# Third attention: sines and cosines in PSUM, last product of twelve steps on GpSimd, and another order of steps

**Profiler page.** One profiled execution on the slowest core, in us unless ns is written; L12 is line 12 of the kernel. 1 busy time (PEld: TensorE's weight loads), 2 busy tenths in 40 slices (PEclk: granted clock), 3 DMA queues, 4 the chain that ended last, 5 costly groups with the idle time before them and its releaser, 6 DMA issues.

```text
span 1047.6 us, 17726 instructions
## 1 busy us (share of the span) xinstructions
PE 857.2 (82%) x6440; PEld 493.9 (47%) x6440; DVE 761.8 (73%) x1826; ACT 446.8 (43%) x993; POOL 156.5 (15%) x182
## 2 busy tenths in 40 slices
PE   3677678799888889889776898899988688886996
PEld 1233234433556657457335376433355335552575
DVE  7886687786576782595487665776589895998575
ACT  1662763311322206316442512332278863898332
POOL 1362262210000202001242520000000000000000
PEclk8798698998989999899888999999995566657598
DMA  7100000000000000000000000000000000000000
GB/s 223 48 1 1 0 1 0 2 0 1 1 1 1 2 2 3 1 2 3 2 0 2 0 2 3 1 1 0 1 2 1 0 1 1 1 1 1 1 8 8
DMA packets 3000, 8.54 MB, mean 8 GB/s; under 512 B 1593, under 2 KB 1593, under 8 KB 2721
## 3 DMA queue, kind: packets, MB, share of 16 engines
q1 hardware_dynamic: 2914, 7.41, 2.4%
HBM read 7.08 MB, written 0.34 MB: 7 GB/s over the span
## 4 chain that ended last, share of the span: by engine, by line
PE 49%; DVE 25%; ACT 6%; issue 4%; POOL 1%; DVEq 0%; ACTq 0%; POOLq 0%
PE banks L1687 3%; PE banks L2759 3%; PE banks L2778 3%; PE banks L619 3%; DVE ffn_maxima L1911 2%; PE banks L1301 2%; PE banks L1971 2%; PE banks L1186 2%; PE banks L1845 1%; PE banks L2950 1%; DVE attn_low L3214 1%; PE banks L1529 1%; DVE attn_e L3232 1%; DVE attn_e L3241 1%; DVE xn L1120 1%
## 5 line engine op out<-in xcount | busy, mean ns | idle before, releaser
L599 POOL TENSOR_TENSOR sums<-sums,neg_half 82x4 f32<-82x4 f32 x44 | 44.8, 1029 | 543.4 <-DVE sums L556 543.4
L732 POOL TENSOR_TENSOR mamba_drive<-mamba_spread_b,mamba_dtx 128x328 f32<-128x328 f32 x64 | 56.6, 890 | 58.3 <-ACT mamba_spread_b L890 28.9
L1015 DVE TENSOR_TENSOR_SCAN mamba_state<-banks,mamba_drive 128x328 f32<-128x328 f32 x64 | 53.5, 836 | 12.1 <-ACT banks L898 5.9
L797 PE MATMUL banks<-mamba_prod,p_embed 128*128 128x328 f32 x128 | 50.5, 481 | 3.9 <-DVE mamba_y L1006 3.3
L1998 ACT ACTIVATE ffn_probs<-banks 82x984 f32<-82x984 f32 x32 | 30.6, 983 | 45.3 <-PE banks L1860 45.0
L619 PE MATMUL banks<-p_embed 128*32 128x256 f32 x168 | 46.4, 400 | 0.8 <-ACT mamba_hid L921 0.5
L1687 PE MATMUL banks<-low,xT 128*82 128x512 f32 x64 | 36.5, 711 | 10.4 <-issue 10.4
L2817 ACT ACTIVATE ffn2b_act<-banks 128x328 f32<-128x328 f32 (+1 forms) x44 | 19.4, 444 | 53.5 <-PE banks L2759 53.5
L1911 DVE TENSOR_REDUCE ffn_maxima<-banks 82x4 f32<-82x328 f32 x64 | 38.6, 660 | 3.8 <-PE banks L1872 3.3
L3329 ACT ACT_TABLE_LOAD x23 | 29.5, 1283 | 27.4 <-DVE ffn_z L1232 12.4
L890 ACT ACTIVATE mamba_spread_b<-banks 128x328 f32<-128x328 f32 x64 | 28.3, 442 | 30.0 <-PE banks L768 30.0
(11 more groups left out here) (438 smaller groups left out, 2311.9 us busy)
## 6 DMA issues: line engine op xcount, KB each, us to landing
p_rest<-p_rest_dram SPq DMA_DIRECT2D x1, 2476.0 KB
low<-p_low_rest_dram SPq DMA_DIRECT2D x1, 1524.5 KB
patches<-p_patches_dram SPq DMA_DIRECT2D x3, 288.0 KB, 3.8
p_pairs<-p_pairs_dram SPq DMA_DIRECT2D x1, 514.0 KB
p_scan<-p_scan_dram SPq DMA_DIRECT2D x1, 419.5 KB
p_narrow_rest<-p_narrow_rest_dram SPq DMA_DIRECT2D x1, 381.0 KB
h<-p_text_dram SPq DMA_DIRECT2D x2, 164.0 KB
out_dram<-h SPq DMA_DIRECT2D x4, 82.0 KB
```

The lines of the kernel that those rows point to most:

```text
L599: pool.tensor_tensor(sums, sums, half, ALU.pow).then_inc(rstd_ready, 1)
L732: pool.tensor_tensor(drive[:, q % 3, :], spread_b[:, q % 3, :], dtx[:, g, :], ALU.mult).then_inc(drive_ready, 1)
L797: pe.matmul(S[:, 0:COLS], w.ident[:, :], prod[:, q % 3, :], start=(q % QG == 0), stop=(q % QG == QG - 1)).then_inc(y_sum, 1)
L1015: dve.tensor_tensor_scan(state[:, q % 3, :], decay_bank(q), drive[:, q % 3, :], 0.0, ALU.mult, ALU.add).then_inc(scanned, 1)
```

**Timings so far.**

| | before |
|---|---|
| median of 3 runs | 1051.54 us |
| profiled execution | 1049.35 us, span 1047.6 us |
| busy over the span | PE 82%, DVE 73%, ACT 43%, POOL 15% |
| 832 to 870 us | PE 29.62, DVE 28.55, ACT 22.88, POOL 0.00 us busy; granted clock 0.63 |
| 947 to 986 us | PE 28.86, DVE 29.28, ACT 23.39, POOL 0.00 us busy; granted clock 0.66 |
| 986 to 1047 us | PE 51.32, DVE 38.44, ACT 20.85, POOL 1.98 us busy; granted clock 0.89 |

**Reference program.**

```python
C1 = PHI * math.sqrt(2.0) * 51.85
C2 = math.pi / PHI
def qrt_damping(x):
    return jnp.sin(C1 * x) * jnp.exp(-(x * x) / PHI) + jnp.cos(C2 * x)
q, k, v = (split_heads(x @ W + b) for W, b in ((Wq, bq), (Wk, bk), (Wv, bv)))
scores = ttt_filter(jnp.einsum('bhqd,bhkd->bhqk', q, k) / jnp.float32(math.sqrt(D_K)))
attn = jax.nn.softmax(scores, axis=-1)
attn = attn * qrt_damping(attn)
ctx = jnp.einsum('bhqk,bhkd->bhqd', attn, v)
return ctx.transpose(0, 2, 1, 3).reshape(B, S, D_LATTICE) @ Wo + bo
```

**Change tried.** The sine goes to PSUM banks 0 and 1 and the cosine to banks 2 and 3, two steps deep each, so that they wait for the product and the sum of two steps back. VectorE keeps the last product of steps 5, 10, 14 and 15; GpSimd makes it in the other twelve. The later values now use banks 4 and 5: two blocks are made ahead of the second loop, two more after ScalarE has taken the first two, and the last two ahead of step 4 of `weigh`. VectorE rather than ScalarE signals that the borrowed tiles are free. All four lists of turns are replaced.

```diff
+    BY_VECTOR = (5, 10, 14, 15)
...
     def v_bank(i):
-        return OTHER + i if i < 2 else (i - 2) % 4
+        return OTHER + i if i < 2 else SCALED + i % 2
...
+    def sine(j):
+        return ps[j % 2][:, 0:SLOTS * SEQ]
+
     def cosine(j):
-        return qf[:, j % 4 // 2, 2 * (j % 2):2 * (j % 2) + 2, :].rearrange("p c n -> p (c n)")[:, 0:SLOTS * SEQ]
+        return ps[2 + j % 2][:, 0:SLOTS * SEQ]
+
+    def by_pool(j):
+        return j not in BY_VECTOR
+
+    def applied(eng, j):
+        last = max(i for i in range(j + 1) if by_pool(i) == by_pool(j))
+        eng.wait_ge(a_pool if by_pool(j) else a_ready, sum(by_pool(i) == by_pool(j) for i in range(last + 1)))
...
         yield from head_gpsimd(pool, w, st, var_ready, rstd_ready)
+        for j in filter(by_pool, range(STEPS)):
+            pool.wait_ge(sum_ready, j + 1)
+            pool.tensor_tensor(flat(frac, j), flat(damp, j), flat(z, j), ALU.mult).then_inc(a_pool, 1)
+            yield
...
-            if i >= 6:
-                pe.wait_ge(v_ready, i - 3)
+            if i >= 4:
+                pe.wait_ge(v_ready, i - 1)
             elif i >= 2:
-                pe.wait_ge(filtered, STEPS)
+                pe.wait_ge(z_ready, STEPS)
...
-            pe.wait_ge(a_ready, j + 1)
+            applied(pe, j)
...
         for i in range(STEPS):
-            if i == 2 or i == 4:
-                values(5 + i // 2)
-                yield
+            if i == 4:
+                for n in (6, 7):
+                    values(n)
+                    yield
             weigh(i)
...
         def sines(j):
             act.wait_ge(rest_ready, j + 1)
             w.tables.use(act, "trig_and_small")
-            act.activation(flat(frac, j), flat(frac, j), ACT.Sin, scale=-BELOW_2PI).then_inc(sin_ready, 1)
+            if j >= 2:
+                act.wait_ge(prod_ready, j - 1)
+            else:
+                act.wait_ge(filtered, STEPS)
+            act.activation(sine(j), flat(frac, j), ACT.Sin, scale=-BELOW_2PI).then_inc(sin_ready, 1)

         def cosines(j):
-            if j >= 4:
-                act.wait_ge(sum_ready, j - 3)
+            if j >= 2:
+                act.wait_ge(sum_ready, j - 1)
...
-            if i % 2 == 0 and i < 3 * PAIRS:
-                values(2 + i // 2)
-                if i == 10:
-                    act.wait_ge(v_ready, 2 * BATCHES)
-                    act.sem_inc(w.low_read, 1)
+            if i % 4 in (1, 2) and i < 3 * PAIRS:
+                values(2 + i // 4 * 2 + i % 4 - 1)
                 yield
...
-            dve.tensor_tensor(flat(damp, j), flat(frac, j), flat(damp, j), ALU.mult).then_inc(prod_ready, 1)
+            dve.tensor_tensor(flat(damp, j), sine(j), flat(damp, j), ALU.mult).then_inc(prod_ready, 1)
...
-            if i >= 2:
+            if i >= 2 and not by_pool(i - 2):
                 apply(i - 2)
                 yield
+        dve.wait_ge(sum_ready, STEPS)
+        dve.sem_inc(w.low_read, 1)
```

The ends of TensorE's list of turns, the last two attentions and the last two `ffn3`:

```diff
-        1, 3, 1, 15, 1, 6, 1, 30, 1, 5, 26, 1, 36, 1, 5, 5, 1, 1, 1, 61, 5, 1, 1, 1, 61, 27, 29,),
+        1, 2, 1, 1, 4, 1, 1, 1, 60, 6, 2, 61, 12, 1, 6, 1, 8, 3, 1, 24,),
```

More of the change, by code:

```diff
@@ L2896, in attn3 @@
         "damp_ready")
-    sin_ready, cos_ready, prod_ready, sum_ready, a_ready, used, o_read = sem(
-        "sin_ready", "cos_ready", "prod_ready", "sum_ready", "a_ready", "used", "o_read")
+    sin_ready, cos_ready, prod_ready, sum_ready, a_ready, a_pool, used, o_read = sem(
+        "sin_ready", "cos_ready", "prod_ready", "sum_ready", "a_ready", "a_pool", "used", "o_read")
     oT_ready, out_ps = sem("oT_ready", "out_ps")
@@ L3351 @@
     "tensor": (
[4 rows of a table removed]
-    "scalar": (
[4 rows of a table removed]
-    "vector": (
[8 rows of a table removed]
[5 rows of a table added]
+    "scalar": (
[5 rows of a table added]
+    "vector": (
[9 rows of a table added]
     "gpsimd": (
-        3, 2, 34, 34, 5, 4, 1, 1, 2, 3, 5, 1, 1, 2, 18, 9, 1, 3, 1, 3, 1, 1, 7, 1, 5, 2, 1, 4, 1, 7, 3, 3, 3,
-        3, 3, 3, 3, 3, 1, 1,),
+        2, 1, 1, 1, 34, 34, 5, 4, 1, 1, 2, 2, 1, 2, 5, 2, 17, 3, 1, 2, 1, 3, 1, 8, 10, 1, 3, 2, 2, 10, 3, 4, 2,
+        3, 3, 1, 1, 2, 15, 13, 1, 3,),
 }
```

**Outcome.** The kernel now needs 2.1% more time.

The changed kernel takes 1076.24 us (median of 4 executions, 1072.81 to 1079.38), the kernel before in the same comparison 1054.92 us: ratio 1.0206, 95% interval 1.0141 to 1.0271. It is slower, by about 21 us. The profiled execution is 1075.48 us with a span of 1073.5 us, against 1047.6 us before. One kernel scatters from one execution to the next, the kernel before by up to 31 us, and its slowest execution goes with the lowest granted clock: 0.858 over the span at 1048.51 us, 0.832 at 1079.67 us. The ratios leave out executions that lie over 1.5% above the fastest of their kernel.

A forecast was written before the change was run, and what follows sets the result against it. TensorE was taken to bound the attention's second loop once VectorE is relieved; 2.5 us for each of two passes (5), 2.4 from a closed gap and 1.5 from the order made about 9 us, so 1042.5 us, range 1030 to 1053.

The forecast's parts named there:

- with one or two microseconds from the rest of the order: Whole kernel, new order of turns outside the other terms: a gain of one or two microseconds, 1.5 in the sum.
- VectorE sheds 7 us a pass, GpSimd has room at 1.33 us a product: Attention's second loop: twelve of 48 VectorE operations go, 7 us a pass; GpSimd needs about 1.33 us for each product.
- What is left is TensorE at a mixed clock: Attention's second loop: TensorE remains the limit, so only one to four of the 7 us come out per pass, 2.5 taken.
- about 31 us: Second loop, TensorE's first weighing to the loop's end at the mixed clock (0.66): about 31 us, against 31.3 before.
- half a microsecond earlier: Second loop: TensorE's weighing begins about half a microsecond earlier, the wait for values 4 and 5 overlapping the first product.
- the 34.5 us for the low level throughout: Second loop, TensorE all at the low clock: weighings 23.8 us, output turns 4.8 and value blocks, 34.5 us in all.
- more if work without gaps holds the clock up: Second loop: more than one to four microseconds per pass come out if gapless TensorE work keeps the clock high; no size.
- The last feed-forward blocks, interleaved, close a gap of 2.4 us: Kernel's end: the last feed-forward block's head inside the one before can close the 2.4 us gap after the last output product.
- The way to the slower side: Both second loops: low TensorE clock throughout costs 2.6 us a pass, order gains nothing, about 1057 us; slower by over 1%: 0.07.

**Why the prediction missed.**

The forecast was 1042.5 us, 9 us faster; measured was 21 us slower. **The main cause: the new lists of turns alone, with the attention as it was, cost about 30 us (1086.6 us, ratio 1.0298), while the edit of the attention gains 5 to 10 us (5.3, 7.8 and 10.4 us between the medians of three pairs of kernels that differ in it).** The largest part of the 30 is TensorE's clock in the first attention, a block that the edit doesn't touch: it ran at 0.73 of full clock instead of 0.96 and took 113.3 us instead of 88.1. With sixteen spare matmuls per pass put at its 2.1 us wait for VectorE's masks, the changed kernel's first attention took 91.3 us and the kernel 1057.3 us instead of 1076.2.

- *The failed step: "with one or two microseconds from the rest of the order".* The order was given a small gain without a look at the early blocks. It cost about 30 us. The traces of the changed kernel and the one before put 25.2 us on the first attention and 14.5 us on the stretch from there to the third, against 3.2 us gained ahead of both. In that middle stretch TensorE idled about as long (60.3 and 59.4 us), but the granted clock was 0.91 instead of 0.95. A feed-forward block there has the low level from about 696 to 727 us:

```profile
698.43 1.92 PE L619 MATMUL banks<-p_embed 128*32 128x256 f32 x4
...
705.76 1.46 PE L2759 MATMUL banks<-ffn2a_x2T,p_rest 64*128 64x328 f32 x4
...
727.97 0.82 PE L2759 MATMUL banks<-ffn2a_x2T,p_rest 64*128 64x328 f32 x4
```

  Four matmuls of `L2759` take 1.46 us there and 0.82 us from 728 us on. With the first attention's wait filled in both, the new lists of turns still took 11.5 us more than the old ones round the same attention (1057.3 and 1045.8 us), and the middle stretch 422.1 us instead of 412.8. No run says which block of it loses the level, or why.

- *VectorE sheds 7 us a pass, GpSimd has room at 1.33 us a product.* Right: 1.23 us each (median), and VectorE waits for nothing of it; TensorE waited for GpSimd three times in the second pass, 1.4 us in all. The second loop of the second pass in the changed kernel, with VectorE's product and sum at 0.58 us spacing:

```profile
978.61 1.23 POOL L2945 TENSOR_TENSOR attn_e<-attn_damp,attn_z 128x492 f32<-128x492 f32 x1 [70.37 <-DVE attn_damp L3273]
...
981.39 0.66 DVE L3268 TENSOR_TENSOR attn_damp<-banks,attn_damp 128x492 f32<-128x492 f32 x1
...
981.97 0.66 DVE L3273 TENSOR_TENSOR attn_damp<-attn_damp,banks 128x492 f32<-128x492 f32 x1
...
1004.65 0.81 PE L3010 MATMUL banks<-attn_e,attn_vals 100*64 100x164 f32 x4
1005.39 0.81 PE L3014 MATMUL banks<-attn_e,attn_vals_rest 64*64 64x164 f32 x4
```

- *What is left is TensorE at a mixed clock, so one to four microseconds come out of each loop, 2.5 as the likeliest.* Right in mechanism, too small in size. The last VectorE product ended at 1000.2 us and TensorE went on alone to 1008.6 us. At a granted clock of about 0.65 the loop went from 38.0 to 34.3 us, so 3.7 us. In the first pass it got 0.72 and took 28.8 us, so 9.2 us: together 12.9 us where 5 were put in. Two terms of the sum were off. From TensorE's first multiplication with the values to the end of the loop "about 31 us" were forecast, which the 34.5 us for the low level throughout do not give by themselves; the second pass took 27.3 us (31.3 before). And that first multiplication began 0.3 us later in the loop, not half a microsecond earlier. The larger gain of the first pass is the "more if work without gaps holds the clock up" of the prediction as far as the clock goes; that the gaps were the reason is not shown, and eight of the ten profiled loops of this attention took 34.1 to 34.3 us.

- *The last feed-forward blocks, interleaved, close a gap of 2.4 us.* Wrong: the stretch became 3.0 us longer. The gap closed, but new waits took its place (5.0 us of TensorE idle in these blocks instead of 2.6), 1.55 us for the tokens of the other pass and 2.36 us until ScalarE had emptied the banks of the other pass's hidden blocks:

```profile
1019.76 0.47 PE L612 MATMUL banks<-p_embed,xn 82*64 82x82 f32 x4 [1.55 <-DVE xn L561]
...
1043.45 8.55 PE L1301 MATMUL banks<-xT,low 128*128 128x328 f32 x24 [2.36 <-ACT ffn_hid L1349]
```

- *The way to the slower side: the low clock throughout both second loops, 1057 us.* It looked for the low clock in the part that was edited. There it did not get worse (0.72 and 0.65 of full clock, 0.63 and 0.65 before); it got worse some 600 us earlier.

Open: why the new order loses the level in the first attention in both passes, in all three profiled executions without the filling, when the pieces are those of the kernel before and the wait of the first pass is its 2.08 us too. The old order is not safe either: with the new attention and the old turns a profiled execution lost it in both passes, for a shorter time (block 99.5 us), although everything up to there is issued as in the kernel before, whose profiled execution kept it (88.1 us). The Trainium skill, "TensorE: Matmul & The Clock Gate", Part 1, under "What's actually happening", says that the chip watches activity in a window which runs free of the kernel, so that the same program changes level at other points from run to run. That pair agrees with it, and so do the four executions at 1084, 1060, 1090 and 1089 us of the changed kernel with the spare matmuls ahead of the scores; no run here shows the window itself.

**What to carry to other kernels.**

A new order of instructions is an edit of the whole kernel, even where the diff of the code is local: forecast it, and measure it, apart from the edit that it comes with. On a TensorE-bound kernel look at the granted clock of every block, not only of the block that was changed. A wait of two microseconds ahead of a long run of small matmuls is a place to fill with spare ones: here it made the changed kernel 19 us faster and the old one steadier, at no cost in time.

**What the runs showed of the hardware.**

- The low level outlasted the wait ahead of it. In the changed kernel TensorE was busy 10.00 of 10.00 us in each of the windows from 280 to 300 us, at a granted clock of 0.50, while in the kernel before the same small matmuls (82 by 82 on 65 columns) ran on at 1.00 behind the same wait. The Trainium skill, "TensorE: Matmul & The Clock Gate", Part 1, says that low is the resting level and that activity releases it; here being busy by the records was not enough for 30 us, and the measurement decides.
- What brings the level back is open. In both passes of the changed kernel's first attention it came back within eight matmuls of 128 by 32 on 256 columns. With the spare matmuls ahead of the scores it came back behind two of them (at 298.9 us), and in the changed kernel's feed-forward block six of them (698.4 to 702 us) ran at the low level, which stayed for another 25 us.
- Two different products of two SBUF tiles met in the same loop. GpSimd's took 1.23 us in the median, and 1.59 us where it started beside one that VectorE made itself, as four of the 24 do in each of the five profiled kernels with the new attention:

```profile
986.89 0.67 DVE L3277 TENSOR_TENSOR attn_e<-attn_damp,attn_z 128x492 f32<-128x492 f32 x1
...
987.05 1.59 POOL L2945 TENSOR_TENSOR attn_e<-attn_damp,attn_z 128x492 f32<-128x492 f32 x1 [1.78 <-DVE attn_damp L3273]
```

  Beside VectorE's operations that take one operand from PSUM, as the product and the sum now do, it kept its 1.23 us. The Trainium skill, "GPSIMD Engine Reference", section "Key points", says that the engine shares its SBUF interfaces with VectorE and contends with instructions of two SBUF inputs; the trace agrees.
